# Gate tiles later and with fewer matmuls, delayed placement of the projections, and batch 1's front turned by DMA, in an attention and mixture-of-experts block

**Profile.** How to read it: one execution, slowest core, us unless ns; L and a number is a source line. 1 busy time by engine, 2 the same in 40 slices (tenths; PEclk the granted TensorE clock), 3 DMA queues, 4 the chain that set the end, 5 groups by cost and what they waited for, 6 DMA issues and landing times.

```text
span 2010.6 us, 26741 instructions
## 1 busy us (share of the span) xinstructions
PE 1914.2 (95%) x10686; PEld 809.3 (40%) x10686; DVE 973.3 (48%) x1470; ACT 712.1 (35%) x868; POOL 524.2 (26%) x606
## 2 busy tenths in 40 slices
PE   6688799999999999999999999999999999999998
PEld 4212455333334444433334445433333444444443
DVE  6785544665335663375533854276533661121122
ACT  4167522134553332214454423213454432311211
POOL 7679688000022530000011631000002351000023
PEclk9799899999999999999999999999999999999999
DMA  6776577421314984412123685522212583212323
GB/s 231 244 257 216 189 267 237 163 76 63 114 48 128 260 252 113 155 52 83 60 101 105 193 278 138 147 84 74 95 74 94 139 241 146 84 52 94 127 86 124
DMA packets 179752, 285.85 MB, mean 142 GB/s; under 512 B 95776, under 2 KB 133920, under 8 KB 171040
## 3 DMA queue, kind: packets, MB, share of 16 engines
q1 hardware_dynamic: 179616, 284.04, 42.9%
HBM read 181.10 MB, written 81.92 MB: 131 GB/s over the span
## 4 chain that ended last, share of the span: by engine, by line
PE 75%; DVE 7%; POOL 6%; DMA 5%; SPq 3%; issue 2%; ACT 1%; POOLq 0%; DVEq 0%; ACTq 0%
PE ps L1100 30%; PE ps L1111 26%; PE ps L975 5%; PE ps L877 4%; PE ps L961 3%; PE ps L925 3%; POOL xres L780 2%; PE ps L893 1%; POOL wso L797 1%; PE ps L1017 1%; DMA scr_w<-wso 1%; DMA scr_qk<-qks 1%; SPq L551 1%; DMA ht<-hrow 1%; POOL wso L793 1%
## 5 line engine op out<-in xcount | busy, mean ns | idle before, releaser
L1100 PE MATMUL ps<-ht,wring 128*128 128x512 f16 x3072 | 696.3, 381 | 11.1 <-ACT hid L1282 6.7
L1111 PE MATMUL ps<-wring,hid 128*128 128x512 f16 x3072 | 700.0, 381 | 0.0
L1100 PEld LDWEIGHTS ps<-ht,wring 128*128 128x128 f16 x3072 | 294.1, 98 | 389.7 <-issue 54.4
L1111 PEld LDWEIGHTS ps<-wring,hid 128*128 128x128 f16 x3072 | 288.1, 98 | 389.1 <-issue 72.2
L1220 ACT ACTIVATE p<-ps 128x1024 f32<-128x1024 f32 x256 | 259.2, 1025 | 332.6 <-PE ps L961 332.0
L1438 DVE TENSOR_REDUCE mpart<-ps 128x2 f32<-128x1024 f32 x218 | 265.9, 1225 | 193.4 <-PE ps L925 192.6
L1590 DVE TENSOR_TENSOR hid<-act,hid 128x512 f16<-128x512 f32 x128 | 93.1, 727 | 324.7 <-ACT hid L1282 324.6
L1281 ACT ACTIVATE act<-ps,b 128x512 f32<-128x512 f32 x128 | 87.8, 686 | 330.0 <-PE ps L1100 330.0
L768 POOL TENSOR_TENSOR vare_y<-mv_y,eps 128x1 f32<-128x1 f32 x32 | 7.5, 233 | 710.8 <-DVE mv_y L1383 710.8
L1609 DVE SCALAR_TENSOR_TENSOR zt<-ps,tvs,zt 128x512 f32<-128x512 f32 x128 | 95.1, 743 | 164.2 <-PE ps L1111 163.9
L975 PE MATMUL ps<-p,v 128*32 128x512 f32 x1024 | 138.1, 612 | 0.5 <-ACT p L1220 0.4
(11 more groups left out here) (150 smaller groups left out, 1572.7 us busy)
## 6 DMA issues: line engine op xcount, KB each, us to landing
wring<-scr_w SPq DMA_DIRECT2D x63, 1024.0 KB, 5.1
scr_w<-wso SPq DMA_DIRECT2D x36, 512.0 KB, 7.0
xa<-in_x SPq DMA_DIRECT2D x32, 512.0 KB, 4.7
xres<-in_x SPq DMA_DIRECT2D x32, 512.0 KB, 4.4
scr_x<-xres SPq DMA_DIRECT2D x32, 512.0 KB, 3.0
scr_z<-zt SPq DMA_DIRECT2D x32, 512.0 KB, 2.8
zt<-scr_z SPq DMA_DIRECT2D x32, 512.0 KB, 4.1
x1b<-scr_x SPq DMA_DIRECT2D x32, 512.0 KB, 4.8
```

The lines of the kernel that those rows point to most:

```text
L1100: last = pe.matmul(dst, wring[:, slot, c, w, f % 2 * P:(f % 2 + 1) * P], ht[a][:, c, half * BANK:(half + 1) * BANK], start=third == 0 and ...
L1111: last = pe.matmul(dst, hid[a][:, c, t * P:(t + 1) * P], wring[:, 2 * dh:2 * dh + 2, c, w, :], start=c == 0 and i == 0, stop=c == DC - 1 a ...
```

**Timings so far.**

| | before |
|---|---|
| time, median of 3 runs | 2016.45 us (2014.27 to 2025.74) |
| the profiled execution: its own time, its span | 2012.32 us, 2010.6 us |
| mean granted TensorE clock | 0.983 |
| busy share: TensorE, VectorE, ScalarE, GpSimd | 95%, 48%, 35%, 26% |
| share of DMA engines' time on the one data queue | 42.9% |

**Computes.**

```python
x = x + layernorm(attention(layernorm(x)))     # qk, v, softmax(q k) / sqrt(128), times v, projection wo
x = x + layernorm(moe(layernorm(x)))

# attention, h the normed input
qk = (h @ Wqk.T + bqk); v = h @ Wv.T + bv
out = (softmax(q @ k.T) / 128 ** 0.5) @ v @ Wo.T + bo

# moe, h the normed input of one batch
ratio = mean(abs(h[307:])) / (mean(abs(h[:307])) + 1e-8)      # split at 0.3 of the rows
scores = softmax(concat(h, ratio) @ gate_w + gate_b)          # [1024, 3], per token
val, idx = top_k(scores, 2);  val = val / (sum(val) + 1e-8)
j0, j1 = idx[0]                                               # the first token picks the batch's two experts
moe = val[:, 0] * expert[j0](h) + val[:, 1] * expert[j1](h)
# expert e: act_e(h @ w1[e] + b1[e]) @ w2[e] + b2[e], with act = tanh, gelu, silu
```

**Modification.** The gate's two weight halves lie side by side, so that one matmul of 6 columns does what two of 3 columns did: 16 matmuls a tile for 24, with one more VectorE addition at the end. Beside experts the gate tiles move from slots 150 to 178 in steps of 4 to slots 164 to 178 in steps of 2. Batch 1 takes the plan of batches 2 and 3: its x is turned by DMA, its first products come at slots 20 and 37 for 17 and 33, its maxima and scores three slots later; in that plan the second half of the front moves one slot later. The DMAs that place q and k come two slots after their store instead of right behind it, except in batch 0. Loads of `wqkv` for batch 1 and of one weight unit of job 0 move to later slots. In batch 0, matmuls without use of their result are added in slots 29 to 38 and behind the gate.

```diff
+    qk_place: dict
 ...
 bare_plan:
+        qk_place={k: n for k, n in qk_evac.items()}
 beside_plan:
-qk_evac=moved(qk, 1),
+qk_evac=moved(qk, 1), qk_place=moved(qk, 3),
-        gate=moved(hidden, glags[3]), sums=sums, order=sums + 4, onward=onward)
+        gate=table(gates), sums=sums, order=sums + 4, onward=onward)
-def turned_by_matmul(slots):
-    return dict(stats=table(slots), norm=moved(slots, 2), turn=moved(slots, 4), high=moved(slots, 4), low=moved(slots, 5))
 def turned_by_dma(slots):
     return dict(stats=table(slots), high=moved(slots, 3), norm=moved(slots, 3), low=moved(slots, 4), turn=moved(slots, 5))
-FIRST_BESIDE = beside_plan(front=turned_by_matmul((2, 5, 8, 11, 18, 21, 24, 27)), qk=(17, 18, 33, 34),
-                           v={19: (0, 1), 20: (2, 3), 35: (4, 5), 36: (6, 7)}, maxima=40, scores=64,
-                           heads=(106, 112, 118, 124, 148, 152, 156, 160), hlags=(2, 3, 5, 6),
-                           hidden=(142, 146, 150, 154, 158, 162, 166, 170), glags=(2, 3, 4, 8), sums=179, onward=183)
-BESIDE = beside_plan(front=turned_by_dma((0, 3, 6, 9, 17, 20, 23, 26)), qk=(20, 21, 36, 37),
-                     v={22: (0, 1), 23: (2, 3), 38: (4, 5), 39: (6, 7)}, maxima=43, scores=67,
+BESIDE = beside_plan(front=turned_by_dma((0, 3, 6, 9, 18, 21, 24, 27)), qk=(20, 21, 37, 38),
+                     v={22: (0, 1), 23: (2, 3), 39: (4, 5), 40: (6, 7)}, maxima=43, scores=67,
                      heads=(109, 115, 121, 127, 148, 152, 156, 160), hlags=(2, 3, 5, 6),
-                     hidden=(142, 146, 150, 154, 158, 162, 166, 170), glags=(2, 3, 4, 8), sums=179, onward=183)
+                     hidden=(142, 146, 150, 154, 158, 162, 166, 170), glags=(2, 3, 4), gates=range(164, 180, 2), sums=179, onward=183)
 ...
-    gw = [small(f"gw{i}", [P, DC, NE], F16) for i in range(2)]
+    gw = small("gw", [P, DC, 2, NE], F16)
 ...
-        return (b + 1, k, BESIDE if b else FIRST_BESIDE) if b + 1 < NB else (None, 0, None)
+        return (b + 1, k, BESIDE) if b + 1 < NB else (None, 0, None)
 SyncE:
-                    if b >= 2:
-                        turn_x(b, s.turn[k])
+                    turn_x(b, s.turn[k])
-                if b and k == 2:
+                if b and k == (8 if b == 1 else 2):
                     load_wqkv(b)
                 if k in s.qk_evac:
                     store_qk(b, s.qk_evac[k])
-                    place_qk(b, s.qk_evac[k])
+                if k in s.qk_place:
+                    place_qk(b, s.qk_place[k])
                     load_unit(e, job, 0, 1)
-                    load_unit(e, job, 0, 2)
+                    if job:
+                        load_unit(e, job, 0, 2)
+                if job == 0 and sk == 11:
+                    load_unit(expert_of(job), job, 0, 2)
 TensorE, gate_tile:
-            products = [(a, w, c) for a, w in THREE for c in range(DC)]
-            for i, (a, w, c) in enumerate(products):
-                last = pe.matmul(ps[:, GATE_BANK, t * NE:(t + 1) * NE], ht[a][:, c, t * P:(t + 1) * P],
-                                 gw[w][:, c, :], start=i == 0, stop=i == len(products) - 1)
+            for a, c in ((0, 0), *((1, c) for c in range(DC)), *((0, c) for c in range(1, DC))):
+                n = NE if a else 2 * NE
+                last = pe.matmul(ps[:, GATE_BANK, 2 * t * NE:2 * t * NE + n], ht[a][:, c, t * P:(t + 1) * P],
+                                 gw[:, c].rearrange("p a e -> p (a e)")[:, 0:n], start=a == 0 and c == 0,
+                                 stop=a == 0 and c == DC - 1)
 TensorE, the walk over slots:
-            if b < 2 and k in s.turn:
-                front_tile(b, s.turn[k])
+            if b == 0 and k in s.turn:
+                front_tile(s.turn[k])
+            if b == 0 and 29 <= k < min(s.scores):
+                keep_busy(PAIR[1], wqkv[:, 0, 0, 0:P], xt0[0][:, 0, :], 3)
             if k == s.order:
                 order(b)
+            if b == 0 and k == s.order:
+                keep_busy(EXPERT[1], ht[0][:, 0, 0:P], ht[0][:, 0, 0:BANK], 12)
 VectorE, gate_b_part:
+            g4 = ps[:, GATE_BANK, 0:2 * TT * NE].rearrange("p (t a e) -> p t a e", a=2, e=NE)
             link(nc.vector.scalar_tensor_tensor(
-                out=lg[:], in0=ps[:, GATE_BANK, 0:TT * NE].rearrange("p (t e) -> p t e", e=NE), scalar=1.0 / WS,
+                out=lg[:], in0=g4[:, :, 0, :], scalar=1.0 / WS,
                 in1=gbase[:].unsqueeze(1).to_broadcast([P, TT, NE]), op0=ALU.mult, op1=ALU.add))
+            link(nc.vector.scalar_tensor_tensor(out=lg[:], in0=g4[:, :, 1, :], scalar=1.0 / WS, in1=lg[:],
+                                                op0=ALU.mult, op1=ALU.add))
 ...
```

More of the change, by code:

```diff
@@ L122, in bare_plan @@
         stats=table(range(8)), norm=table(range(1, 9)), turn=table((2, 3, 4, 5, 6, 8, 9, 10)),
-        high=table((3, 4, 5, 6, 7, 9, 10, 11)), low=table(range(4, 12)), qk=qk, qk_evac=qk_evac, v=v, v_evac=v_evac,
+        high=table((3, 4, 5, 6, 7, 9, 10, 11)), low=table(range(4, 12)), qk=qk, qk_evac=qk_evac, qk_place={k: n for k, n in qk_evac.items()}, v=v, v_evac=v_evac,
         maxima={13 + i: i for i in range(MAXIMA)}, join=table((29, 45, 61, 77)),
@@ L138, in bare_plan, with beside_plan @@
         gate=table((171, 177, 192, 212, 218, 225, 233, 237)), sums=239, order=242, onward=241)
-def beside_plan(front, qk, v, maxima, scores, heads, hlags, hidden, glags, sums, onward):
+def beside_plan(front, qk, v, maxima, scores, heads, hlags, hidden, glags, gates, sums, onward):
     joins = [maxima + 16 * u + 16 for u in range(UNITS)]
@@ L146, in beside_plan @@
     return Plan(
-        **front, qk={k: ((n, 0, NPROD),) for n, k in enumerate(qk)}, qk_evac=moved(qk, 1),
+        **front, qk={k: ((n, 0, NPROD),) for n, k in enumerate(qk)}, qk_evac=moved(qk, 1), qk_place=moved(qk, 3),
         v={k: tuple((u, 0, NPROD) for u in us) for k, us in v.items()}, v_evac=v,
@@ L843, in _, with front_tile @@
     def _(pe):
-        def front_tile(b, t):
-            pe.wait_ge(front_norm, b * TT + t + 1)
+        def front_tile(t):
+            pe.wait_ge(front_norm, t + 1)
             if t >= 2:
-                pe.wait_ge(front_lo, b * TT + t - 1)
-            elif b:
-                pe.wait_ge(gate_done, b)
+                pe.wait_ge(front_lo, t - 1)
             bank = PAIR[t % 2]
@@ L852, in front_tile @@
             for c in range(DC):
-                last = pe.transpose(dst[:, c, :], x_tile(b, t)[:, c * P:(c + 1) * P], ident[:])
+                last = pe.transpose(dst[:, c, :], x_tile(0, t)[:, c * P:(c + 1) * P], ident[:])
             last.then_inc(front_tp, 1)
@@ L862, in qk_unit @@
                     pe.wait_ge(w_high, 1)
-                if n % 2 == 0 and b >= 2:
+                if n % 2 == 0 and b:
                     for t in range(4 * half, 4 * half + 4):
-                        pe.wait_ge(x_turned[t], (b - 1) * 32)
+                        pe.wait_ge(x_turned[t], b * 32)
                 elif n % 2 == 0:
@@ L1168, in front_normal, with front_high @@
             normalise("x", 0, t, xa0[:, t, :], xa0[:, t, :]).then_inc(front_norm, 1)
[L1170 to L1176, removed]
+        def front_high(t):
+            act.wait_ge(front_tp, t + 1)
             bank = PAIR[t % 2]
             src = ps[:, bank:bank + 2, :].rearrange("p a (c q) -> p (a c) q", q=P)
-            nc.scalar.activation(x_half(b, t // 4)[0][:, :, t % 4 * P:(t % 4 + 1) * P], src, ACT.Copy
+            nc.scalar.activation(x_half(0, t // 4)[0][:, :, t % 4 * P:(t % 4 + 1) * P], src, ACT.Copy
                                  ).then_inc(front_hi, 1)
@@ L1185, in row_high @@
             if t >= 2:
-                act.wait_ge(x_turned[t - 2], (b - 1) * 32)
+                act.wait_ge(x_turned[t - 2], b * 32)
             normalise("x", b, t, x_row(t, 0), xa[:, t % 3, :]).then_inc(front_hi, 1)
@@ L1320, in slot @@
                     front_normal(s.norm[k])
-                if b >= 2 and k in s.high:
+                if b and k in s.high:
                     row_high(b, s.high[k])
                 elif k in s.high:
-                    front_high(b, s.high[k])
+                    front_high(s.high[k])
                 if k in s.qk_evac:
@@ L1399, in front_normal, with front_low @@
         def front_normal(b, t):
[L1400 to L1403, removed]
+            dve.wait_ge(front_hi, b * TT + t + 1)
             nc.vector.tensor_scalar(xa[:, t % 3, :], xa[:, t % 3, :], mv["x"][:, t, 0:1], rstd["x"][:, t:t + 1],
                                     ALU.subtract, ALU.mult).then_inc(front_norm, 1)
-        def front_low(b, t):
-            dve.wait_ge(front_hi, b * TT + t + 1)
-            low(x_half(b, t // 4), t % 4, PAIR[t % 2]).then_inc(front_lo, 1)
+        def front_low(t):
+            dve.wait_ge(front_hi, t + 1)
+            low(x_half(0, t // 4), t % 4, PAIR[t % 2]).then_inc(front_lo, 1)
         def row_low(b, t):
@@ L1413, in row_low @@
             if t >= 2:
-                dve.wait_ge(x_turned[t - 2], (b - 1) * 32)
```

(7 more changed lines are left out.)

**Estimate beforehand.** Beside the experts TensorE, 95% busy, was taken as the bound; the bare stage hangs on GpSimd's splits and the tail's chain. Gains of 6 + 8 + 6 = 20 us led from 2016 to 1997 us, expected between 1987 and 2010 us.

**Effect.** Change in run time: +0.92%.

The changed kernel is slower: 2034.1 us (median of 7 runs, 2031.87 to 2043.58) against 2014.5 us for the kernel before beside it, a ratio of 1.0092 with a 95% interval of 1.0066 to 1.0119. The profiled execution has a span of 2032.3 us, 21.7 us above the 2010.6 us of before.

What follows compares the result with a forecast made beforehand.

Steps and rivals of the forecast that it cites:

- 6 us of gate matmuls: Gate: 512 matmuls for 768 save 8.1 us, of which batch 0's quarter falls into the bare stage; 6 us counted.
- 8 us of waits for the gate's turned rows: Gate tiles beside experts: of TensorE's 10.2 us of waits in six places, 8 us go; the last tile keeps its slot.
- 6 us net for turning batch 1's x by DMA: Batch 1's front: 13 us of transposes and a wait saved, 7 us given back as a wait; net 6 us.
- the price of turning batch 1's front by DMA: Batch 1's front: late statistics and turning DMAs make the first projection wait at slot 20; 7 us given back.
- 13 us of TensorE transposes and a wait: Batch 1's front: half of the 128 transposes, about 10.8 us, and a 2.4 us wait go; 13 us saved.
- its strongest contrary case: 16 transposing DMAs delay batch 1's projections and second-layer weight pieces by 35 us together, for 2031 us; slower given 0.07.
- The gate terms: Gate beside experts: 6 us from fewer matmuls and 8 us from removed waits for turned rows.
- The later placement of q and k: Beside experts: it frees SyncE, but TensorE shows no wait on those transfers; 0 us.
- The added matmuls: Bare stage: they may lift the clock from 0.50, yet occupy TensorE themselves; 0 us.

**Why the prediction was wrong.**

The forecast was 1997 us, from three gains: 6 us of gate matmuls, 8 us of waits for the gate's turned rows, and 6 us net for turning batch 1's x by DMA. The kernel took 2034.1 us. (2016.45 us less the 20 us of the sum is 1996.5 us; nothing hangs on the half us.)

**The step that failed: the price of turning batch 1's front by DMA.** The forecast took 13 us of TensorE transposes and a wait as saved and gave 7 us back, as one wait at the first projection. The main cause of the slowdown is this part of the change: with batch 1's front put back on TensorE, with its slots of before and with the two loads that the change had postponed, and all the rest of the change kept, the kernel took 2002.2 us, a ratio of 0.9931 (0.9911 to 0.9951) to the kernel before. The stretch from the first matmul of batch 0's first expert to the first one of that expert's second layer took 126.7 us in place of 158.8 us. The loads are not the cause by themselves: with them alone put back, and the turns left to DMA, four runs had a median of 2033.15 us.

**What the 32 us consist of.** In the stretch of the changed kernel TensorE waited 24.7 us in two places for turned x, 5.2 us for ScalarE's hidden tiles and 3.0 us for q's evacuation, 32.9 us in all; with the front on TensorE it waited 1.8 us there. (A wait for the first weights, 2.9 and 3.1 us, lies just ahead of the stretch in both.) The waits are 31.1 of the 32.1 us. The transposes that left gave nothing back: TensorE was busy for 125.83 us in the changed stretch (683 matmuls) and for 124.94 us with the transposes (753). The forecast had counted 10.8 us for them, half of the 21.7 us of both batches; in the kernel before batch 1's took 9.3 us, in the one with the front put back 8.3 us. The difference is the clock: in the changed stretch the same 384 expert matmuls of the first layer took 90.0 us for 86.9 us, and the 96 projections to q and k 25.1 us for 21.4 us. The whole stretch in one line, with the columns of the tables by stretch (busy us and count of PE, PEld, DVE, ACT and POOL, then granted clock, DMA share, GB/s), first of the changed kernel:

```profile
241.00:399.80 158.80, 125.83 (x683) 59.28 (x684) 59.59 (x68) 33.16 (x47) 102.79 (x82) 0.90 0.81 241
```

and of the one with the front on TensorE:

```profile
242.20:368.90 126.70, 124.94 (x753) 64.92 (x753) 57.12 (x71) 32.41 (x47) 93.39 (x79) 1.00 0.80 275
```

The granted clock, as a mean of the stretch, was 0.90 against 1.00. Behind each of the two waits for turned x the matmuls ran slow for a while, as in the changed kernel's own timeline, where 24 of them took 7.40 us right behind the first wait (7.03 us behind the second) and 5.34 us later:

```profile
297.36 7.40 PE L871 MATMUL ps<-xt,wqkv 128*128 128x512 f16 x24 [12.66 <-DMA xt<-xrow]
304.60 1.89 PE L1096 MATMUL ps<-ht,wring 128*128 128x512 f16 x8
306.33 5.34 PE L871 MATMUL ps<-xt,wqkv 128*128 128x512 f16 x24
...
362.97 7.03 PE L871 MATMUL ps<-xt,wqkv 128*128 128x512 f16 x24 [12.06 <-DMA xt<-xrow]
```

The Trainium skill, page "TensorE: Matmul & The Clock Gate", Part 1, section "What's actually happening", says that the clock gate is set by how busy the engine has been of late; this trace agrees, with 0.66 in the 15 us that hold most of the first wait and 0.93 ahead of it. Not all of the slow clock lies behind those waits: in the first 16 us, ahead of them, it was 0.81, and 1.00 in the kernel with the front on TensorE. That is about 3 us (0.19 x 16, an estimate) for which no run shows the turns as the cause.

**Why the turned x came late: DMA engines full, first of all.** Multiplied out, the DMA engines are busy for 0.81 x 158.8 = 128.6 us of the stretch, against 0.80 x 126.7 = 101.4 us with the front on TensorE: the sixteen turns are some 27 us of the time of all sixteen engines. They came where 16 weight pieces were loaded and 20 stored, and the turns of tiles 2 and 3 right behind two loads of 1.5 and 1 MB that the change had postponed, for which the forecast had no term. SyncE's own queue shows the crowding: a turning DMA, 1.3 us to issue in batch 2's front (median), held SyncE for up to 7.4 us, 10.73 us for the two of tile 3.

```profile
255.09 1.37 SPq L508 DMA_TRANSPOSE xt<-xrow_hi  x1
256.50 1.32 SPq L508 DMA_TRANSPOSE xt<-xrow_lo  x1
...
269.47 6.88 SPq L508 DMA_TRANSPOSE xt<-xrow_hi  x1
276.39 3.59 SPq L508 DMA_TRANSPOSE xt<-xrow_lo  x1
...
284.54 10.73 SPq L508 DMA_TRANSPOSE xt<-xrow  x2
```

With the DMAs of the last 20 weight pieces cut to an eighth of their bytes, and every instruction kept, the stretch fell to 140.4 us and the waits for turned x to 10.7 us; that is 18.4 of the 32 us. With GpSimd's work on those pieces cut instead, it stayed at 155.1 us with 25.0 us of waits. The Trainium skill, page "DMA: Bandwidth & Descriptors", section "Issuing engines are not separate DMA queues", says that DMAs run on the same 16 engines and interleave, whoever starts them. That turns and pieces share them agrees with the small DMAs, where only the pieces' bytes were cut and the waits for turned x fell from 24.7 to 10.7 us; SyncE issued every DMA here, so no run shows the rest.

**The other 14 us are a row of limits close behind.** With the DMAs and GpSimd's work of those pieces both cut, 136.5 us were left, 14.1 us of them waits for turned x, and the DMA share was still 0.98 in 257 to 283 us, where most turns of the first four tiles were issued. With small DMAs and the two postponed loads put back, the first wait all but vanished (0.9 us), but the stretch stayed at 141.1 us, as x's statistics then waited behind GpSimd's splits and TensorE, in turn, 5.4 us for q's evacuation. With the placement of q and k moved behind the turns the second wait fell from 12.1 to 8.6 us. How the 14 us divide among the turns' own traffic, GpSimd, SyncE's list, the order of the loads and the clock is not settled; these parts overlap, and one removed lets the next one show. The forecast had seen full DMA engines and a busy GpSimd, but put a price on the first half of batch 1's projections alone and took the second half as free. It had also named an outcome like this as its strongest contrary case, with 35 us and 2031 us, and gave it too small a chance. Of the two delays of that case one came, that of both halves of the projections; for the second layer's weight pieces TensorE did not wait in this trace, so that the nearness of the number is in part luck.

**The gate terms, 14 us forecast, brought no measurable time.** A gate tile did become shorter, from 0.76 to 0.55 us, and the wait for its turned rows fell from 10.2 to 4.8 us. But the parts of the span that hold the three tails beside experts took 1.3, 0.2 and 2.1 us more than before. The waits moved to other places and grew; for batch 2's tail, TensorE's waits after the change were

```profile
PE ps L1107 <- DVE zt L1604: 2.8, 2, 2.0
PE ps L1011 <- DVE ot L1464: 2.6, 2, 1.5
PE ps L1036 <- DMA ht<-hrow: 2.4, 2, 2.2
```

7.8 us in all, and before it

```profile
PE ps L1041 <- DMA ht<-hrow: 3.3, 2, 2.1
PE ps L1017 <- DVE ot L1472: 0.9, 1, 0.9
```

4.2 us. Over the three tails the waits went from 13.0 to 21.1 us, 8.1 us more, while the gate matmuls saved some 5 us (24 tiles of 0.21 us); that is about what the tails lost. The forecast took TensorE's own work as what bounds the tail. That TensorE now comes earlier to the tail's other hand-overs, whose chain lies on other engines, and waits there is a reading of these lines; no run moved the gate tiles alone.

**The later placement of q and k, forecast at 0 us, was right:** alone on the kernel before it gave a ratio of 1.0000 (0.9981 to 1.0018). The fronts of batches 2 and 3 still became 3.8 and 4.9 us shorter in the whole change, which the forecast had not counted, and with batch 1's front put back on TensorE all three fronts were over 4 us shorter than before. In batch 2's front ScalarE waited 15.4 us for turned tiles before and 5.4 us after, and TensorE's waits for ScalarE's hidden tile in the fronts of batches 2 and 3, 3.4 and 3.3 us, were gone. What differs there from the later placement alone is the second half's shift by one slot; that shift was not run by itself, so this is a reading of the trace.

**The added matmuls, forecast at 0 us,** went with a higher clock at 92 to 102 us, 0.76 for 0.50, and a bare stage shorter by 1.2 us; with batch 1's front put back on TensorE, and these matmuls kept, the clock there was 0.74 and the bare stage took 242.2 us, as before. No gain is shown.

**What to carry to other kernels.**

Before moving work from a compute engine to DMA, multiply the DMA share by the length of the stretch, piece by piece, and add the moved transfers at their cost in engine time: here 101 us of 127 were taken, the turns added 27 us, and it was the two full pieces (257 to 298 and 326 to 363 us, DMA share 1.00 to 1.03), not the mean of 0.81, that ended in the waits. A wait that is removed from a chain can come back in another place: here the gate's wait fell by 5.4 us and the tails took no less, so compare the whole stage, not the wait. And a long idle time of TensorE can be paid twice: behind the waits of 12.7 and 12.1 us, 24 matmuls took 7.40 and 7.03 us in place of 5.34 us.

**What the runs showed of the hardware that was not expected.**

A turning DMA of 128 x 1024 float16 took SyncE 1.24 to 1.4 us to issue where the DMA engines were not full, and up to 7.4 us where their share was 1.0: the issue itself took longer, and all DMAs behind it in SyncE's list came later. In the stretch, 16 turns (4.2 MB, 16,896 more packets under 512 B over the whole program) used about 27 us of all sixteen engines.
